# Layer 0 of two batches as three rounded products, and the last batch's row numbers and gathers issued earlier

**Profiler page.** The page is one execution under the profiler, slowest core; times in us unless marked ns, Lnnn a source line. Parts: engine busy times, 40 slices in busy tenths (PEclk is TensorE's granted clock), DMA queues, the critical chain, the costliest instruction groups (busy, mean ns, idle before and its releaser), DMA issues.

```text
span 207.9 us, 2694 instructions
## 1 busy us (share of the span) xinstructions
PE 199.5 (96%) x858; PEld 155.9 (75%) x858; DVE 152.9 (74%) x306; ACT 99.7 (48%) x157; POOL 105.3 (51%) x82
## 2 busy tenths in 40 slices
PE   7989999999999999799999999999999999999991
PEld 3448768687788878568888888888888888888870
DVE  0399999979899664689898999986377292861832
ACT  3699999986964725206063126204591323142100
POOL 2000389585985957776665782404940105458200
PEclk9999999999999999999999999999999999999998
DMA  5999939366774932736999676999591547640106
GB/s 173 382 421 406 423 116 238 119 152 202 152 115 147 200 99 33 118 54 186 305 298 355 138 151 188 309 404 264 145 289 61 224 183 214 168 175 0 54 0 210
DMA packets 19810, 40.88 MB, mean 197 GB/s; under 512 B 3280, under 2 KB 7376, under 8 KB 18768
## 3 DMA queue, kind: packets, MB, share of 16 engines
q1 hardware_dynamic: 16688, 36.20, 52.2%
q0 software_dynamic: 2816, 4.20, 13.4%
q10 hardware_dynamic: 288, 0.26, 0.4%
HBM read 30.16 MB, written 8.40 MB: 186 GB/s over the span
## 4 chain that ended last, share of the span: by engine, by line
PE 54%; DMA 16%; DVE 13%; issue 5%; ACT 5%; POOL 5%; POOLq 0%; SPq 0%
PE bank L1765 31%; PE bank L1779 16%; DMA x_sb<-y_table,ff_row 8%; DMA y_table<-val 4%; DMA wide_raw<-in_W_t 3%; PE bank L1726 3%; DVE top L1295 3%; PE bank L1752 3%; DVE found L1299 3%; DVE hexp L1270 2%; DVE val L1289 2%; POOL x_sb L857 2%; ACT hexp L970 1%; POOL ff_row L845 1%; POOL ring L832 1%
## 5 line engine op out<-in xcount | busy, mean ns | idle before, releaser
L1765 PE MATMUL bank<-acts,ring 128*128 128x512 f32 x288 | 66.8, 390 | 0.0
L1765 PEld LDWEIGHTS bank<-acts,ring 128*128 128x128 f32 x288 | 53.9, 188 | 11.3 <-DVE ring L1250 0.2
L1701 PE MATMUL bank<-wide,acts 128*128 128x512 f32 x192 | 48.0, 405 | 0.2 <-DVE acts L1278 0.2
L832 POOL TENSOR_TENSOR ring<-ring_raw,ring 128x1024 fp32r<-128x1024 f32 x13 | 32.8, 2531 | 26.5 <-ACT ring L963 15.4
L1701 PEld LDWEIGHTS bank<-wide,acts 128*128 128x128 f32 x192 | 35.8, 188 | 11.1 <-issue 3.3
L1779 PE MATMUL bank<-ring,wide 128*128 128x512 f32 x144 | 33.7, 390 | 0.0
L857 POOL DMA_INDIRECT x_sb<-y_table,ff_row x16 | 27.0, 1690 | 10.2 <-DVE found L1299 3.7
L963 ACT CAST ring<-ring_raw 128x1024 fp32r<-128x1024 f32 x24 | 25.0, 1051 | 14.7 <-DMA ring_raw<-in_gate_up_t 7.4
L1779 PEld LDWEIGHTS bank<-ring,wide 128*128 128x128 f32 x144 | 27.0, 188 | 5.6
L1726 PE MATMUL bank<-ring,first_xnT 128*128 128x512 f32 x96 | 23.6, 396 | 0.5 <-DVE first_xnT L1332 0.5
L838 POOL TENSOR_TENSOR acts<-hexp,acts 128x512 fp32r<-128x512 f32 x8 | 10.8, 1439 | 22.2 <-ACT acts L987 22.2
(11 more groups left out here) (88 smaller groups left out, 233.0 us busy)
## 6 DMA issues: line engine op xcount, KB each, us to landing
ring_raw<-in_gate_up_t SPq DMA_DIRECT2D x16, 512.0 KB, 7.1
x_sb<-in_x SPq DMA_DIRECT2D x4, 1024.0 KB, 13.3
ring_raw<-in_down_t SPq DMA_DIRECT2D x8, 512.0 KB, 8.4
y_table<-val SPq DMA_DIRECT2D x16, 256.0 KB, 4.1
out<-x_sb SPq DMA_DIRECT2D x16, 256.0 KB, 4.3
val<-in_x SPq DMA_DIRECT2D x4, 1024.0 KB
acts_raw<-blocks SPq DMA_DIRECT2D x32, 64.0 KB, 2.5
ctxT<-in_ctx_t SPq DMA_DIRECT2D x4, 256.0 KB, 7.0
```

Source lines behind the costliest of these rows:

```text
L832: nc.gpsimd.tensor_tensor(ring[:, r % RING, LO, :], ring_raw[:, r % RING, LO, :], ring[:, r % RING, HI, :].bitcast(F32), ALU.subtract).the ...
L1701: last = nc.tensor.matmul(bank[Y_BANK[n]][:, :], hT[:, b % 2, c, w, t * P:(t + 1) * P], W1p[:, c, v, :], start=False, stop=(c == KC - 1 an ...
L1765: last = nc.tensor.matmul(bank[(UP_BANK if half else GATE_BANK)[KC * e + c]][:, :], ring[:, r % RING, w, col:col + P], xnT[:, (e - 1) % 2, ...
```

**Timings so far.**

| what | before |
|---|---|
| time, median of 3 | 208.82 us (207.74 to 209.56) |
| profiled execution: time / span of the profile | 209.65 us / 207.9 us |
| TensorE (PE) matmul busy | 199.5 us (96%), 858 records |
| VectorE (DVE) busy | 152.9 us (74%) |
| GpSimd (POOL) busy | 105.3 us (51%) |
| ScalarE (ACT) busy | 99.7 us (48%) |
| layer 0 products (L1693) | 32 records, 15.5 us |
| gathers (L857), look-ups (L845) | 16 and 16, 27.0 and 17.0 us of GpSimd |
| GpSimd idle from 2.5 us | until 23.9 us |
| y_table store, issue to landing (median) | 4.1 us |
| gather, issue to landing (median) | 5.8 us |
| TensorE's granted clock | 0.997 |

**Computes.**

```python
def xattn_one_graph(feats, adj, W, a_self, a_neigh, b):      # one layer, 8 heads of 64
    feat = einsum('nf,hfo->hno', feats, W)
    e = leaky_relu(attn_self[:, :, None] + attn_neigh[:, None, :], 0.2)
    alpha = softmax(e + -1e10 * (1.0 - adj)[None], axis=-1)
    out = einsum('hnm,hmo->hno', alpha, feat) + b[:, None, :]
    return elu(concat_of_heads(out))

# x: [4, 512, 512], ctx_512: [4, 512, 128]
x = x + two_layers(ctx_512, layernorm(x))     # layer 0: 128 -> 512, layer 1: 512 -> 512
# 4 experts, row n goes to expert n % 4
gate, up = split(einsum('bgeh,ehd->bged', layernorm(x), gate_up_proj))
x = x + einsum('bgei,eih->bgeh', silu(gate) * up, down_proj)
```

**Patch.**

- The product of layer 0 for batches 2 and 3 is made as three rounded products instead of one f32 product. GpSimd makes the HI and LO parts of `W0` and of the two batches' context ahead of all its other work (6 instructions of 128x512). They lie in ring slots 6 and 8, so the loads into these slots wait for layer 0.
- VectorE makes the row numbers of batch 3 (`rows(3)`) ahead of `y_value(12)`, and their store is issued ahead of `store_y(12)`.
- GpSimd issues the look-ups `follow(3, 0)`, `follow(3, 1)` and the gathers of batch 3 earlier; `gather(0, 2)`, `follow(1, 2)` and `follow(1, 3)` go behind.
- VectorE's order around it is changed: `first_inner_low(1)` goes behind `x2_stats(1, 3)`, `turned_low(0, 3)` behind `first_inner(2)`, `r_low(7)` behind `normalize(1, 3)`, and `y_value(15)` ahead of `first_inner(0)`.

```diff
+        W0p = ring[:, 8, HI, :].rearrange("p (v d) -> p v d", v=2)
+        ctxp = {2: ring[:, 6, HI, :].rearrange("p (v n) -> p v n", v=2),
+                3: ring[:, 8, LO, :].rearrange("p (v n) -> p v n", v=2)}
...
+                elif r == 6:
+                    sp.wait_ge(h_done, KC * 3)
+                elif r == 8:
+                    sp.wait_ge(h_done, KC * B)
...
             load_r(8)
+            store_f(3)
             store_y(12)
-            store_f(3)
             store_y(13)
...
+            def l0_parts(n, loaded, raw, parts):
+                pool.wait_ge(loaded, 16)
+                nc.gpsimd.tensor_copy(parts[:, HI, :], raw).then_inc(l0_hi, 1)
+                pool.wait_ge(l0_hi, n + 1)
+                nc.gpsimd.tensor_tensor(parts[:, LO, :], raw, parts[:, HI, :].bitcast(F32), ALU.subtract)\
+                    .then_inc(l0_lo, 1)
...
+            w0_parts()
+            ctx_parts(1, 3)
+            ctx_parts(2, 2)
             h_low(1, 0)
...
             follow(2, 1)
+            gather(2, 0)
+            r_low(4)
             follow(0, 3)
-            gather(2, 0)
-            gather(0, 2)
-            follow(1, 2)
-            r_low(4)
-            x2_inverse(0, 2)
             follow(3, 0)
             follow(3, 1)
-            follow(1, 3)
+            x2_inverse(0, 2)
             gather(3, 0)
             gather(3, 1)
             gather(2, 1)
+            follow(1, 3)
             x2_inverse(0, 3)
+            follow(1, 2)
+            x2_inverse(1, 0)
+            follow(2, 2)
+            follow(3, 2)
+            gather(0, 2)
+            x2_inverse(1, 2)
             gather(1, 2)
-            follow(2, 2)
-            x2_inverse(1, 0)
-            follow(2, 3)
-            follow(3, 2)
-            x2_inverse(1, 2)
             gather(2, 2)
             gather(3, 2)
+            follow(2, 3)
...
+            rows(3)
             y_value(12)
+            x2_stats(0, 2)
             y_value(13)
-            rows(3)
-            x2_stats(0, 2)
+            x2_moments(0, 2)
             y_value(14)
-            x2_moments(0, 2)
+            y_value(15)
             first_inner(0)
-            y_value(15)
             normalize(0, 2)
...
             first_inner(1)
-            r_low(7)
             x2_stats(0, 3)
             x2_moments(0, 3)
             x2_stats(1, 0)
             x2_stats(1, 1)
             normalize(0, 3)
+            x2_moments(1, 0)
+            x2_moments(1, 1)
+            x2_stats(1, 2)
+            x2_stats(1, 3)
             first_inner_low(1)
-            x2_moments(1, 0)
-            x2_stats(1, 2)
-            x2_moments(1, 1)
-            x2_stats(1, 3)
             x2_moments(1, 2)
-            turned_low(0, 3)
+            x2_moments(1, 3)
             normalize(1, 0)
             normalize(1, 1)
+            first_inner(2)
+            turned_low(0, 3)
             output(0, 0)
-            x2_moments(1, 3)
-            x2_stats(2, 0)
-            x2_moments(2, 0)
-            first_inner(2)
             normalize(1, 2)
             normalize(1, 3)
-            x2_stats(2, 1)
+            r_low(7)
...
             def layer0(b, c):
                 n = KC * b + c
+                if b >= 2:
+                    if c == 0:
+                        pe.wait_ge(l0_lo, 3)
+                    for j, (w, v) in enumerate(TERMS):
+                        last = nc.tensor.matmul(bank[Z_BANK[n]][:, :], W0p[:, w, c * P:(c + 1) * P], ctxp[b][:, v, :],
+                                                start=(j == 0), stop=(j == 2))
+                    last.then_inc(h_done, 1)
+                    return
```

More of the change, by code:

```diff
@@ L550, in build @@
         h_done = sem("h_done")
+        l0_hi = sem("l0_hi")
+        l0_lo = sem("l0_lo")
         h_exp = sem("h_exp")
@@ L828, in _, with w0_parts, ctx_parts @@
                                     pattern=[[-1, P]], channel_multiplier=1).then_inc(consts_made, 1)
+            def l0_parts(n, loaded, raw, parts):
[4 more added lines that the diff above has]
+                    .then_inc(l0_lo, 1)
+            def w0_parts():
+                l0_parts(0, w_loaded[0], W0_f[:, :], W0p)
+            def ctx_parts(n, b):
+                l0_parts(n, ctx_loaded[b], ctxT[:, b, :], ctxp[b])
             def r_low(r):
@@ L1580, in _ @@
             turned_low(1, 3)
+            x2_stats(2, 0)
             first_inner_low(2)
+            x2_moments(2, 0)
+            x2_stats(2, 1)
             x2_moments(2, 1)
```

**After the run.** The kernel now needs 2.1% more time.

The changed kernel is slower: 213.22 us (median of 4, 211.45 to 214.29) beside 209.19 us for the kernel before (median of 4, 207.74 to 211.46). The ratio is 1.0208, with a 95% interval of 1.0105 to 1.0311. The forecast was 206.2 us. Medians in this document are over all executions, but a ratio compares only the executions of either kernel within 1.5% of its fastest one, since some executions of the same kernel are a few per cent slower (here 211.46 us of the kernel before is left out).

The account below looks back on a forecast made before the run. The prediction took TensorE, busy for 96% of the span, to bound the kernel: 1.8 us less work plus 0.8 us of pauses make 2.6 us, so 208.8 - 2.6 = 206.2 us, with a range of 204.3 to 208.2 us.

Parts of the forecast that it names:

- The price of the products: Layer 0 of batches 2 and 3: f32 product 0.91 us, three rounded ones 0.68; eight times the difference is 1.8 us.
- GpSimd's six instructions for the parts: GpSimd makes the parts while it idles, from 2.5 to 23.9 us; expected to be free.
- 1.8 us less work on TensorE: Layer 0 products: 1.8 us come off TensorE and count in full towards the 2.6 us gain.
- the gather of batch 3 would go out some 5 us earlier: Issued at 79.34 us before; its last condition becomes stored block 15, at about 73 to 74 us.
- 0.8 us of pauses that were to come back: TensorE's pauses for batch 3's normed rows and turned parts: of roughly 2 us, only 0.8 us come back.
- this new wait: TensorE, arriving 1.8 us earlier, waits again: first_inner_low(1) and turned_low(0, 3) land near 83 us, behind two later gathers' statistics.
- kept to the end because the later stages follow TensorE's own progress: Stages after the changed part: the whole 2.6 us gain lasts to the end, giving 206.2 us.
- The prediction's own case for a slower kernel: Gathers land 5 us later, first_inner_low(1) holds TensorE past 87.87: about 210.5 us; slower by over 1% has chance 0.06.

**Why the prediction was wrong.**

The main cause of the measured slowdown, 213.22 us instead of 209.19, is that the new orders of VectorE and GpSimd brought two pairs of instructions together of which one holds the other up. VectorE's `normalize` (a TENSOR_SCALAR over SBUF, 0.54 us when alone) fell into GpSimd's `r_low` (a TENSOR_TENSOR of 128x1024, about 2.4 us) at 107 us and again at 135 us, and took 2.88 and 2.64 us: both times it ended 0.3 us behind `r_low`. VectorE was late with the low parts that TensorE needed, and TensorE lost 4.24 us between the start of expert 1 and the end. With the first `normalize` moved ahead of two other instructions and nothing else changed, it took 0.53 us again, the pauses of TensorE at 114, 128 and 138 us were gone, and the ratio fell from 1.0208 (1.0105 to 1.0311) to 1.0081 (1.0027 to 1.0136). With a useless maximum of 1.2 us put into the kernel before, so that the same two instructions met, its `normalize` took 2.52 us and the kernel became slower by 1.56% (0.5% to 2.6%).

The Trainium skill, page "SBUF — State Buffer", section "Who interferes with whom", describes it: VectorE and GpSimd share a pair of SBUF ports; a VectorE instruction in a mode with two ports, which tensor_scalar can enter, and a GpSimd instruction exclude each other for the whole instruction, and one of VectorE with two SBUF inputs contends with a GpSimd instruction that reads SBUF. The traces agree, with 2.88 and 2.64 us instead of 0.54 for the first kind and, in the kernel before with the rounded products alone, 4.68 us instead of 2.49 for four of the second.

Point by point:

- The price of the products was right. A f32 product of layer 0 costs 0.91 us and three rounded ones 0.68: from one layer 0 product to the next, with nine others between, TensorE now takes 24.18 - 21.45 = 2.73 us instead of 2.95. GpSimd's six instructions for the parts did fit into its idle time, but they were not free, as the forecast took them to be: one VectorE instruction with two inputs in SBUF stands beside them, and it took 0.90 us instead of 0.68 in the changed kernel and 1.54 to 1.79 us in four other kernels with these parts, in two of which TensorE waited 1.0 us for it.
- That 1.8 us less work on TensorE are 1.8 us less time was wrong. From a busy share of 96% it was taken that TensorE bounds the kernel, and that every microsecond of its work counts. In the first 53 us it was fed just in time by others: the first layer 1 product of the last batch waits for a low part that GpSimd makes behind a gather, and this gather waits for a stored block. From the first layer 1 product to that one it took 39.99 us in the kernel before and 40.31 in the changed one, and with layer 0 cut to one rounded product, 5.4 us less work, it took 39.61. With the products alone, without the new orders, the median was 209.98 us beside 209.68 for the kernel before; a gain is not shown (the ratio of 0.991 rests on two executions).
- That the gather of batch 3 would go out some 5 us earlier was half right: it went from 79.34 to 76.53 us. That block came later than reckoned, since VectorE makes the last two row blocks (`y_value(14)` and `y_value(15)`) behind the statistics of another gather (as before; `y_value(13)` now stands there too), for which VectorE waited until 69.55 us; the gather of batch 3 then waited for the store of block 15 as its last condition. Expert 0's last products of batch 1 (`first_down(1)`) started at 88.14 us (85.2 forecast, 87.87 before), and its first products of batch 3 (`first_gate(3)`) at 90.97 (88.8 forecast, 91.36 before). Counted from the first layer 1 product, `first_gate(3)` came 0.8 us later than before, so of the 0.8 us of pauses that were to come back nothing is seen. The forecast saw this new wait, and undersized it by 3 us.
- The step that failed most is the last one, that the gain would be "kept to the end because the later stages follow TensorE's own progress". No wait of TensorE showed behind 91 us in the timeline of before, and that was taken for slack. VectorE had little of it: in that stretch it was busy for 39.0 of the 43 us from 98 to 141, and its `normalize` ended at 106.34, only 0.63 us ahead of the `r_low` that would have held it. The new orders delayed it by 1.37 us (VectorE now waited until 100.67 us for a gather that goes out behind two look-ups), and the meeting added the rest.
- The prediction's own case for a slower kernel was named in the wrong place. It saw TensorE held past 87.87 us by late gathers, and put that at 210.5 us. TensorE was held, to 88.14 us, but expert 1 began no later than before (98.63 instead of 99.26 us), and the time was lost behind it. In the trace of the kernel with the new orders alone (213.40 us) that case did come true: a pause of 3.09 us for a late gather, and expert 1 2.35 us late.

What stays open: with the meeting taken away the changed kernel is still 0.8% (0.3% to 1.4%) slower than the kernel before. Its trace shows the stretch behind expert 1's start 0.9 us longer, with a pause of 0.2 us at 148.8 us for an output addition of VectorE; VectorE stood there behind ScalarE, which had waited for a load of weights until 145.91 us (144.70 in the kernel before). Why the load came later is not shown. Open, too, is how often the second pair, at 135 us, meets. Of the eight traces only that of the changed kernel has that second `normalize` held; in the kernel with the new orders alone and in the one with the useless maximum it started 0.31 and 0.16 us ahead of `r_low` and took 0.54 us, though the first pair had met. The 1.95 us that the pause behind it cost belong to this one trace.

**What to carry to other kernels.**

A change of order on VectorE or GpSimd is not free even if nobody waits for what is moved: list which VectorE instructions (tensor_scalar over SBUF, or two SBUF inputs) stand beside which GpSimd arithmetic, and put one that reads PSUM, or a reduction, into the time that GpSimd is busy. A look at the margins helps: here 0.63 us lay between a `normalize` and the `r_low` that would hold it. In a trace, compare the duration of equal instructions: a normalize that takes 2.9 us instead of 0.54, with no idle time ahead of it, is a wait that no view of waits lists. And a matmul engine that is 96% busy can still be fed just in time; before work taken from it is counted as time, look for the start that follows another engine's at a constant distance.

**What the runs showed of the hardware.**

- The exclusion has a fixed end. The long `normalize` ended 0.30 us after `r_low` at 109.75 us, 0.27 after the one at 137.62, 0.28 in the kernel before with a useless maximum ahead, and 0.30 in the changed kernel with two gathers put ahead of two look-ups.
- VectorE's record can start first and still lose. In the kernel with the two gathers ahead, `normalize` started at 110.81 us, while GpSimd issued a gather (110.44 to 111.99), and ended at 114.70, only behind the `r_low` that GpSimd began at 111.44. The Trainium skill, page "SBUF — State Buffer", section "Who interferes with whom", says that whoever issues first gets the shared pair for the whole instruction; by the starts in the profile this trace does not show that.
- GpSimd can be the one that takes longer. With the useless maximum in the kernel before, `r_low` started at 134.40 us, 0.16 us behind a `normalize` that a VectorE instruction with two inputs in SBUF followed; it took 3.24 us, where the one at 106.36 us of the same trace took 2.40, and the two of VectorE took their usual 0.54 and 0.68.
- What reads PSUM and one SBUF tile was not held. In the kernel before, `inner` took 0.69 us at 108.19, in the middle of an `r_low` from 106.97 to 109.38. With the first `normalize` of the changed kernel moved ahead, a reduction over one SBUF tile took 2.28 us beside `r_low`, as it does otherwise.
- In the kernel with the two gathers ahead, TensorE paused for 2.80 us until 116.16 us; the granted clock was 0.50 (1.2 GHz) from 116 to 122 us, and 12 products took 5.26 us instead of 2.72. In the kernel with the new orders alone, behind a pause of 3.09 us that ended at 76.47 us, it stayed at 1.00 (2.4 GHz), and 12 products took 2.85 us: the length of the pause alone does not decide.
